# Taking the mean of the second layer norm into the gate and expert weights, and transposing the loaded expert rows as they are

## The chip, the core and the metric

One NeuronCore of one Trainium2 chip runs the whole program. The metric is the device time of one execution, in microseconds. The kernel was written in Bass, with hand-placed semaphores: every engine runs its own instruction list in order, and an instruction waits only where a `wait_ge` stands ahead of it.

## What is computed

Input x is 32 sequences of 256 rows of 128 channels. Cut to what matters here:

```python
h = tok(x)                                   # 7 taps: tanh(conv) gates, summed -> 32 x 250 x 128
h = h + attn(layernorm(h))                   # attention over 250 rows, softmax over the query axis
xf = layernorm(h)                            # second layer norm, (h - mean) * rstd
idx = argmax(xf @ Wg + bg)                   # one of 8 experts for each of the 8000 rows
out = h + (relu(xf @ W1[idx] + b1[idx]) @ W2[idx] + b2[idx])
```

where `layernorm(x) = (x - mean(x)) / sqrt(var(x) + 1e-5)` over the 128 channels, W1 is 8 x 128 x 256 and W2 is 8 x 256 x 128.

## The kernel before

**Part 1** takes the 32 sequences in 16 groups of two (500 rows, four tiles of 125). A software pipeline runs 20 steps: in step t the engines work on taps of group t, the rest of the taps and the sum of group t-1, the attention of group t-2, the read of attention and the second norm of group t-3 and the routing of group t-4. Six steps are written out, five loop turns of two steps follow, and the last four steps (s = 16 to 19) are written out again. In every step each engine has a fixed order of pieces, the `step` function of its block.

The second norm of a group: DVE adds the attention's read to the residual and writes `rows` (L869, `add_read`, which waits until the rows of two groups ago have been sent out), takes statistics (L875) and moments (L880), which land in two spare columns of `rows`, SHIFT and RSTD. POOL turns them into -mean*rstd and rstd in four small operations (`normal`, L506 to L511, called by `norm_h2`). ACT makes `xf` with scale and bias (L697), PE transposes it and multiplies by the gate weights `wg_s`, DVE picks the expert and the row's place (L887 to L941). POOL then waits for the place, and sends the 125 rows of each tile, with their columns SHIFT, RSTD and TOKEN, by four indirect DMAs to a DRAM buffer `routed` sorted by expert (L538, L541, `route`). After these four DMAs stands `norm_h` of the next step, which the attention of the group behind it needs.

**Part 2** runs 70 slots of 128 rows, each of one expert. SP loads a slot's rows into a ring of eight tiles `tl` (L427); ACT normalizes them to `xs` (L725); PE transposes (L1262), ACT copies to `xsT` (L720); PE multiplies by W1 of the expert (L1251); DVE computes `res` = row + b2 (L1007) and `hid` = product + b1 (L1009); PE transposes `hid` (L1267), ACT applies relu (L730); PE multiplies by W2 (L1275); DVE adds `res` (L995); POOL copies the token numbers (L575) and scatters the 128 finished rows by an indirect DMA (L580). `step2` of each engine writes these as a pipeline whose stages lag behind the load by 0 to 5 slots. The first 24 slots hold rows of the first 13 groups and start within the last steps of part 1: `slots_at(point)` runs a few `step2` steps (AT: 1, 1, 1, 1, 3, 3, 2, 2, 2) at places that each engine's `step` names. In step 17 these are, for PE, point 0 after `turn_m`, point 1 after `queries` and `keys`; for DVE, point 0 ahead of `place_ranks` and point 1 between `place_ranks` and `place_own`. After slot 19 SP writes eight padding tiles (L442), then loads slot 20 and the rest. From slot 24 on a loop runs eight slots a turn; PE and DVE load the expert numbers of a turn into registers first.

The lines that follow are the functions that the change touches.

Of the kernel before, what the change touches and what calls it, by code (L numbers as in the profile page):

```python
# [54 lines left out]
def audio_tower(nc, x, tok_w, wk, bk, wq, bq, wv, bv, w1, b1, w2, b2, wg, bg, out):  # L55
# [13 lines left out]
    ROW = D + 3  # L69
    SHIFT, RSTD, TOKEN = D, D + 1, D + 2  # L70
# [20 lines left out]
    with ctx:  # L91
# [58 lines left out]
        stats2 = sb("stats2", [128, TILES, 6])  # L150
        xf = sb("xf", [128, 2, TILES, 128])
# [38 lines left out]
        xs = sb("xs", [128, 2, 128])  # L190
# [13 lines left out]
        score_bank = [q_bank, k_bank]  # L204
        gate_out = turn_bank[0:HALF, 0:TILES * E].rearrange("p (j e) -> p j e", e=E)
# [75 lines left out]
        xs_ready = sem("xs_ready")  # L281
# [12 lines left out]
        CONSTS = 21  # L294
# [25 lines left out]
        LAST_LAG2 = 5  # L320
# [64 lines left out]
        def _(sp):  # L385
# [12 lines left out]
            sp.dma_start(w1_s[:, :, :], w1.rearrange("e d h -> d e h")).then_inc(late_in, 16)  # L398
# [60 lines left out]
        def _(pool):  # L459
# [8 lines left out]
            pool.memset(padding_rows[:, TOKEN:ROW].bitcast(UINT32), NOWHERE).then_inc(padding_made, 1)  # L468
            pool.memset(ones_bf[:, :], 1.0).then_inc(consts_made, 1)
# [33 lines left out]
            def normal(mean, var, moments_ready, steps, rstd_ready, g):  # L503

                pool.wait_ge(moments_ready, g.count(1, 1))
                pool.tensor_tensor(var, var, eps_s[0:HALF, :], ALU.add).then_inc(steps, 1)  # L506
                pool.tensor_tensor(mean, zero_s[0:HALF, :], mean, ALU.subtract).then_inc(steps, 1)
                pool.wait_ge(steps, g.count(3, 1))
                pool.tensor_tensor(var, var, power_s[0:HALF, :], ALU.pow).then_inc(steps, 1)
                pool.wait_ge(steps, g.count(3, 3))  # L510
                pool.tensor_tensor(mean, mean, var, ALU.mult).then_inc(rstd_ready, 1)  # L511

            def norm_h(g):
                normal(norm1[0:HALF, g.of(2), :, 0], norm1[0:HALF, g.of(2), :, 1], moments1_ready, norm1_steps,
                       rstd1_ready, g)
# [47 lines left out]
            def step2(t, s):  # L563
                if in_slots(s, 5):

                    pool.wait_ge(done_ready, t.count(1, -4))
                    pool.wait_ge(token_at_ready, t.count(1, -4))  # L567
                if in_slots(s, 4):

                    j = t + -4  # L570
                    if j.at_least(RING):
                        pool.wait_ge(done_out[j.of(OUTS)], j.uses(OUTS, 16))
                    if s == 4:
# [4 lines left out]
                if in_slots(s, 5):  # L578
                    j = t + -5
# [37 lines left out]
        def _(act):  # L617
# [98 lines left out]
            def step2(t, s):  # L716
                if in_slots(s, 1):
                    j = t + -1
# [8 lines left out]
                if in_slots(s, 3):  # L727
                    j = t + -3
# [59 lines left out]
        def _(dve):  # L788
# [83 lines left out]
            def stats_h2(g):  # L872
                dve.wait_ge(h2_ready, g.count(1, 1))
                for j in range(TILES):
# [3 lines left out]
            def moments_h2(g):  # L878
                for j in range(TILES):
                    ins = dve.bn_aggr(rows[0:HALF, g.of(2), j, SHIFT:SHIFT + 2], stats2[0:HALF, j, :])  # L880
# [105 lines left out]

            experts = Column(dve, 1, E - 1)

            def step2(t, s):
                if in_slots(s, 5):  # L990
                    j = t + -5
# [5 lines left out]
                if in_slots(s, 2):  # L997


                    j = t + -2  # L1000
                    if s == 2:
                        dve.wait_ge(table_ready, 1)
                        dve.wait_ge(late_in, 16 * (3 + HC))
# [11 lines left out]
            def step(t, s):  # L1015
                if in_groups(s, 3):
# [84 lines left out]
        def _(pe):  # L1101
# [141 lines left out]

            experts = Column(pe, 1, E - 1)

            def step2(t, s):
                if in_slots(s, 2):
                    j = t + -2
# [5 lines left out]
                if in_slots(s, 1):  # L1254
                    j = t + -1
                    if s == 1:
                        pe.wait_ge(table_ready, 1)
                        pe.wait_ge(late_in, 16 * (3 + HC))
# [4 lines left out]
                if in_slots(s, 3):  # L1263
                    j = t + -3
# [5 lines left out]
                if in_slots(s, 4):  # L1270
                    j = t + -4
# [10 lines left out]
            def step(t, s):  # L1282
                if s == 2:

                    pe.wait_ge(values_scaled, 2)
                    pe.wait_ge(consts_made, CONSTS + 1)
                if s == 19:
# [7 lines left out]
                if in_groups(s, 1):  # L1295
                    conv(t + -1, 4)
                if in_groups(s, 3):
# [17 lines left out]
                if s == 18:  # L1315
                    slots_at(5)
                if in_groups(s, 2):
# [55 lines left out]
```

## Time and profile before

| | |
|---|---|
| runs of the kernel | 410.27, 410.34 and 415.78 us, median 410.34 us |
| profiled execution, first to last instruction | 413.8 us |
| PE busy | 354.6 us (86%) |
| DVE, ACT, POOL busy | 283.6, 265.8, 285.1 us (69%, 64%, 69%) |
| costliest line on POOL | 64 indirect DMAs of L541 (77.4 us) and 70 of L580 (70.0 us) |
| the normalization that the change removes | L725 on ACT, 70 times, 33.9 us |

The span of 413.8 us is the profiled execution's own time; the page lists no time around it. Busy shares are means over two parts of the program with different limits, so what a change is worth has to be read in the stretch where it acts. A timeline row gives the start, the duration, engine and line, the tile written and those read, how many instructions were merged into it, and in brackets the engine's idle time ahead of it with what ended it.

### The profile page before, as it was taken

Reading aid. Unit: us, or ns where it says so; the run is one execution under the profiler, and the core shown is the slowest. Engines: PE = TensorE matmul, PEld = TensorE weight load, DVE = VectorE, ACT = ScalarE, POOL = GpSimd, SP = SyncE. Lnnn points to the kernel's source line nnn. Section 1 sums busy time; section 2 is a strip of 40 time slices with the busy share of each in tenths; the row PEclk is TensorE's granted clock in tenths of the full one; section 3 lists DMA queues with packets and bytes.
Section 4 is the critical chain, followed back from the end, with each engine's and each line's share of the span. In section 5 each row is a group of like instructions: output and inputs, shape, how many; then the busy total and the mean of one; then the engine's idle time right before and its main releaser. Section 6 shows DMA issues by size and latency. Waiting matters only on the chain. (4 is left out here: it accounts for less than half of the span.)

```text
span 413.8 us, 8428 instructions
## 1 busy us (share of the span) xinstructions
PE 354.6 (86%) x1921; PEld 250.9 (61%) x1922; DVE 283.6 (69%) x957; ACT 265.8 (64%) x727; POOL 285.1 (69%) x448
## 2 busy tenths in 40 slices
PE   7889988979979888897997998778868699999980
PEld 5355745646546565573664656557647498888870
DVE  1978887877966878786796687845663466666650
ACT  4567956857857677675785777638633466666640
POOL 2446348677694786866868478754788778888882
PEclk9999999999999999998998899959995989999996
DMA  7900001011110110110110001021132523333310
GB/s 202 331 25 29 0 27 51 18 36 26 34 45 13 38 36 22 45 26 25 29 30 18 15 11 26 14 68 26 44 82 66 139 79 91 84 96 88 100 45 0
DMA packets 31911, 22.53 MB, mean 54 GB/s; under 512 B 7315, under 2 KB 29526, under 8 KB 31760
## 3 DMA queue, kind: packets, MB, share of 16 engines
q1 hardware_dynamic: 24528, 13.90, 12.3%
q0 software_dynamic: 7360, 8.37, 7.1%
q8 instruction: 9, 0.15, 0.1%
q14 instruction: 14, 0.11, 0.1%
HBM read 13.29 MB, written 9.38 MB: 55 GB/s over the span
## 5 line engine op out<-in xcount | busy, mean ns | idle before, releaser
L1142 PE MATMUL conv_bank<-xT,tokw 128*128 128x500 f32 x224 | 113.2, 604 | 6.9 <-DVE prod L798 5.9
L541 POOL DMA_INDIRECT routed<-rows,row_at x64 | 77.4, 1209 | 23.6 <-issue 23.6
L798 DVE TENSOR_TENSOR prod<-conv_bank,xT 128x500 f32<-128x500 f32 x112 | 73.7, 669 | 19.9 <-ACT conv_bank L634 18.4
L580 POOL DMA_INDIRECT out_dram<-done_rows,token_at x70 | 70.0, 1000 | 12.9 <-issue 7.5
L634 ACT ACTIVATE conv_bank<-conv_bank 128x500 f32<-128x500 f32 x112 | 64.4, 576 | 13.5 <-PE conv_bank L1142 13.5
L526 POOL TENSOR_TENSOR prod<-prod 128x500 f32<-128x500 f32 x48 | 59.7, 1245 | 11.0 <-DVE prod L798 7.9
L1142 PEld LDWEIGHTS conv_bank<-xT,tokw 128*128 128x128 f32 x224 | 37.0, 192 | 29.0 <-issue 16.4
L642 ACT ACTIVATE m<-h_bank,norm 125x128 f32<-125x128 f32 x64 | 24.1, 456 | 23.7 <-POOL norm L511 23.7
L725 ACT ACTIVATE xs<-tl 128x128 f32<-128x128 f32 x70 | 33.9, 484 | 6.5 <-DMA tl<-routed 6.5
L1007 DVE TENSOR_TENSOR res<-tl,b_s 128x128 f32<-128x128 f32 x70 | 21.0, 300 | 23.1 <-PE conv_bank L1251 11.3
L660 ACT ACTIVATE qT<-q_bank,bq_s 128x500 f32<-128x500 f32 x16 | 10.9, 678 | 27.5 <-PE q_bank L1163 27.5
L697 ACT ACTIVATE xf<-rows 125x128 f32<-125x128 f32 x64 | 26.2, 483 | 0.0
L1156 PE MATMUL h_bank<-ident,m 125*128 125x125 f32 x64 | 10.7, 292 | 17.9 <-DVE hm L836 17.8
L1156 PEld LDWEIGHTS h_bank<-ident,m 125*128 125x128 f32 x64 | 7.0, 145 | 30.0 <-DVE hm L836 29.7
L538 POOL TENSOR_TENSOR next_token<-next_token,group_step 128x4 uint32<-128x4 uint32 x16 | 3.2, 198 | 31.0 <-DVE row_at L941 30.8
L1251 PE MATMUL conv_bank<-w_s,xsT 128*128 x66 | 22.4, 423 | 0.9 <-DVE table L983 0.5
L869 DVE TENSOR_TENSOR rows<-read_bank,hm 125x512 f32<-125x512 f32 x16 | 11.1, 692 | 16.5 <-DMA routed<-rows,row_at 15.7
L1219 PEld LDWEIGHTS turn_bank<-wg_s,xfT 128*125 128x125 f32 x128 | 15.2, 188 | 10.9 <-ACT xfT L705 10.9
L1275 PE MATMUL conv_bank<-w_s,hidT 128*128 x132 | 21.7, 290 | 0.0
L1163 PE MATMUL q_bank<-mT,wq_s 128*128 128x500 f32 x32 | 20.9, 739 | 0.9 <-ACT mT L652 0.9
L720 ACT ACTIVATE xsT<-conv_bank 128x128 f32<-128x128 f32 x33 | 9.1, 277 | 18.3 <-PE conv_bank L1262 18.2
L687 ACT ACTIVATE vs<-vb,rden 125x128 f32<-125x128 f32 x64 | 20.3, 391 | 0.7 <-DVE rden L862 0.6
(207 smaller groups left out, 893.0 us busy)
## 6 DMA issues: line engine op xcount, KB each, us to landing
tl<-routed SPq DMA_DIRECT2D x70, 65.5 KB, 1.9
x_in<-in_x_dram SPq DMA_DIRECT2D x16, 256.0 KB, 2.8
out_dram<-done_rows,token_at POOLq DMA_INDIRECT x70, 2.3
w_s<-in_L_ffn_W_dram SPq DMA_DIRECT2D x1, 1024.0 KB, 5.6
w_s<-in_L_ffn_W_dram SPq DMA_DIRECT2D x2, 512.0 KB, 7.1
b_s<-in_L_ffn_b_dram SPq DMA_DIRECT2D x1, 1024.0 KB, 8.9
routed<-rows,row_at POOLq DMA_INDIRECT x64, 3.3
routed<-padding_rows SPq DMA_DIRECT2D x9, 65.5 KB, 2.8
```

Source lines behind the costliest of these rows:

```text
L526: pool.tensor_tensor(prod[:, g.of(2), 0], prod[:, g.of(2), 0], prod[:, g.of(2), k], ALU.add)\
L541: pool.indirect_dma_start(out=routed, out_offset=bass.IndirectOffsetOnAxis(ap=row_at[0:HALF, g.of(2), j:j + 1], axis=0), in_=rows[0:HALF, ...
L580: pool.indirect_dma_start(out=out_rows, out_offset=bass.IndirectOffsetOnAxis(ap=token_at[:, j.of(RING):j.of(RING) + 1], axis=0), in_=done_ ...
L634: act.activation(bank, bank, ACT.Tanh).then_inc(conv_tanh, 1)
L642: ins = act.activation(m[0:HALF, g.of(2), j, :], tiles_of(h_bank)[:, j, :], ACT.Identity, bias=norm1[0:HALF, g.of(2), j, 0:1], scale=norm1 ...
L697: ins = act.activation(xf[0:HALF, g.of(2), j, :], rr[:, j, 0:D], ACT.Identity, bias=rr[:, j, SHIFT:SHIFT + 1], scale=rr[:, j, RSTD:RSTD + 1])
L725: act.activation(xs[:, j.of(2)], row[:, 0:D], ACT.Identity, bias=row[:, SHIFT:SHIFT + 1], scale=row[:, RSTD:RSTD + 1]).then_inc(xs_ready, 1)
L798: dve.tensor_tensor(prod[:, g.of(2), k].rearrange("p (b t) -> p b t", b=PER), w, xT[:, g.of(2), :, k:k + L], ALU.mult).then_inc(conv_mul, 1)
L1007: dve.tensor_tensor(res[:, j.of(RING)], tl[:, j.of(RING), 0:D], b2_s[:, bass.ds(e, 1), :].rearrange("p a d -> p (a d)"), ALU.add)
L1142: pe.matmul(conv_bank[n][:, 0:GT], tokw[:, k, :], xT[:, g.of(2), :, TAPS - 1:TX], start=True, stop=True).then_inc(conv_mm, 1)
L1251: pe.matmul(slot_bank(j)[:, D:D + H], xsT[:, j.of(2)], w1_s[:, bass.ds(e, 1), :].rearrange("p a h -> p (a h)"), start=True, stop=True)\
L1275: ins = pe.matmul(slot_bank(j)[:, D + H:2 * D + H], hidT[:, j.of(2), n * 128:(n + 1) * 128], w2_s[:, bass.ds(e, 1), n, :].rearrange("p a d ...
```

## The change

For each of the 8 experts, (h - mean) * rstd @ W1 equals rstd * (h @ (W1 - column mean of W1)), and likewise for the gate. The change takes the column means out of `w1_s` and `wg_s` once: PE multiplies them by a matrix filled with 1/128 (four products of 512 columns and one of 8), DVE subtracts the results. After that

- `norm_h2` on POOL has two operations (add eps, power) in place of four; the moments go to a tile of their own, `norm2`, and only rstd is written into `rows`, behind a wait for the rows sent two groups ago. `rows` loses the column SHIFT.
- ACT makes `xf` by a scale alone.
- In part 2 the step from `tl` to `xs` is gone: PE transposes `tl` itself, and `hid` becomes product * rstd + b1, in one DVE instruction with rstd as a scalar for each partition.
- All later stages of the slots move one step forward (lags 0 to 4 in place of 0 to 5), at the same points of the last steps.

```diff
-    ROW = D + 3
-    SHIFT, RSTD, TOKEN = D, D + 1, D + 2
+    ROW = D + 2
+    RSTD, TOKEN = D, D + 1
...
+        mean_bank = [q_bank, k_bank, read_bank]
+        CENTER = -(-E * H // 512)
-        LAST_LAG2 = 5
+        LAST_LAG2 = 4
...
+            pool.memset(mean_s[:, :], 1.0 / D).then_inc(consts_made, 1)
...
             def norm_h2(g):
-                normal(rows[0:HALF, g.of(2), :, SHIFT], rows[0:HALF, g.of(2), :, RSTD], moments2_ready, norm2_steps,
-                       rstd2_ready, g)
+                var = norm2[0:HALF, g.of(2), :, 1]
+                pool.wait_ge(moments2_ready, g.count(1, 1))
+                pool.tensor_tensor(var, var, eps_s[0:HALF, :], ALU.add).then_inc(norm2_steps, 1)
+                pool.wait_ge(norm2_steps, g.count(1, 1))
+                if g.at_least(2):
+                    pool.wait_ge(routed_out[g.of(2)], g.uses(2, 16 * TILES))
+                pool.tensor_tensor(rows[0:HALF, g.of(2), :, RSTD], var, power_s[0:HALF, :], ALU.pow)\
+                    .then_inc(rstd2_ready, 1)
...
                 for j in range(TILES):
-                    ins = act.activation(xf[0:HALF, g.of(2), j, :], rr[:, j, 0:D], ACT.Identity,
-                                         bias=rr[:, j, SHIFT:SHIFT + 1], scale=rr[:, j, RSTD:RSTD + 1])
+                    ins = act.activation(xf[0:HALF, g.of(2), j, :], rr[:, j, 0:D], ACT.Copy,
+                                         scale=rr[:, j, RSTD:RSTD + 1])
...
# ACT, step2
-                if in_slots(s, 0):
-                    j = t
-                    act.wait_ge(slot_loaded[j.of(RING)], j.uses(RING, 16, 16))
-                    row = tl[:, j.of(RING)]
-                    act.activation(xs[:, j.of(2)], row[:, 0:D], ACT.Identity, bias=row[:, SHIFT:SHIFT + 1],
-                                   scale=row[:, RSTD:RSTD + 1]).then_inc(xs_ready, 1)
...
# DVE
+            def center_experts():
+                for n in range(CENTER):
+                    dve.wait_ge(means_mm, n + 1)
+                    part = w1_s[:, :, :].rearrange("p e h -> p (e h)")[:, n * 512:(n + 1) * 512]
+                    dve.tensor_tensor(part, part, mean_bank[n % 3][:, :], ALU.subtract).then_inc(means_taken, 1)
+                dve.wait_ge(means_mm, CENTER + 1)
+                dve.tensor_tensor(wg_s[:, :], wg_s[:, :], mean_bank[CENTER % 3][:, 0:E], ALU.subtract)\
+                    .then_inc(means_taken, 1)
...
-                if in_slots(s, 2):
+                if in_slots(s, 1):
...
-                    dve.tensor_tensor(hid[:, j.of(2)], slot_bank(j)[:, D:D + H],
-                                      b1_s[:, bass.ds(e, 1), :].rearrange("p a h -> p (a h)"), ALU.add)\
-                        .then_inc(hid_ready, 1)
+                    dve.scalar_tensor_tensor(hid[:, j.of(2)], slot_bank(j)[:, D:D + H], tl[:, j.of(RING), RSTD:RSTD + 1],
+                                             b1_s[:, bass.ds(e, 1), :].rearrange("p a h -> p (a h)"), ALU.mult,
+                                             ALU.add).then_inc(hid_ready, 1)
...
             def step(t, s):
+                if s == 2:
+                    center_experts()
...
# PE
+            def mean_experts(parts):
+
+                pe.wait_ge(experts_in, 16)
+                pe.wait_ge(consts_made, CONSTS)
+                for n in parts:
+                    if n > 2:
+                        pe.wait_ge(means_taken, n - 2)
+                    pe.matmul(mean_bank[n % 3][:, :], mean_s[:, :],
+                              w1_s[:, :, :].rearrange("p e h -> p (e h)")[:, n * 512:(n + 1) * 512],
+                              start=True, stop=True).then_inc(means_mm, 1)
...
-                    pe.wait_ge(xs_ready, j.count(1, 1))
+                    pe.wait_ge(slot_loaded[j.of(RING)], j.uses(RING, 16, 16))
...
-                    pe.transpose(slot_bank(j)[:, 0:D], xs[:, j.of(2)], ident[:, :]).then_inc(xs_turned, 1)
+                    pe.transpose(slot_bank(j)[:, 0:D], tl[:, j.of(RING), 0:D], ident[:, :]).then_inc(xs_turned, 1)
...
# PE, step: at the start of s == 2, ahead of conv(1, 4)
+                    mean_experts(range(3))
...
                     conv(t + -1, 4)
+                if s == 2:
+                    mean_experts(range(3, CENTER))
+                    mean_gate()
...
+                if s == 2:
+                    pe.wait_ge(means_taken, CENTER + 1)
                 if in_groups(s, 2):
                     queries(t + -2)
```

## Rows read from the trace of the kernel before

**Rows 1.** Windows: stretch, busy time by engine, granted clock, DMA share, GB/s

```profile
340.00:360.00 20.00, 18.08 (x129) 16.28 (x129) 12.98 (x44) 13.11 (x44) 17.45 (x29) 1.00 0.32 87
268.00:280.00 12.00, 9.06 (x34) 6.33 (x34) 4.74 (x23) 4.68 (x12) 7.22 (x14) 0.57 0.29 66
```

**Rows 2.** Timeline: POOL and DVE around the scatters of part 2

```profile
328.14 0.99 POOL L580 DMA_INDIRECT out_dram<-done_rows,token_at  x1 [0.16 <-issue]
...
335.59 0.99 POOL L580 DMA_INDIRECT out_dram<-done_rows,token_at  x1 [0.48 <-POOL token_at L575]
...
401.71 0.29 DVE L995 TENSOR_TENSOR done_rows<-k_bank,res 128x128 f32<-128x128 f32 x1 [0.49 <-PE k_bank L1275]
...
405.05 0.97 POOL L580 DMA_INDIRECT out_dram<-done_rows,token_at  x1 [0.30 <-issue]
```

**Rows 3.** Timeline: PE's first product of a slot, within a loop turn and at its start

```profile
345.20 0.69 PE L1251 MATMUL read_bank<-w_s,xsT 128*128 x2 [1.00 <-issue]
...
360.20 0.65 PE L1251 MATMUL conv_bank<-w_s,xsT 128*128 x2
...
361.46 0.65 PE L1251 MATMUL conv_bank<-w_s,xsT 128*128 x2
```

**Rows 4.** Timeline: one step of part 1, PE's wait, and the cycle through POOL and DVE

```profile
155.32 0.65 PE L1156 MATMUL h_bank<-ident,m 125*128 125x125 f32 x4 [1.21 <-DVE hm L836]
...
161.69 0.16 DVE L941 CAST row_at<-row_sum 125x4 uint32<-125x4 f32 x1
...
162.00 0.20 POOL L538 TENSOR_TENSOR next_token<-next_token,group_step 128x4 uint32<-128x4 uint32 x1 [2.67 <-DVE row_at L941]
...
170.66 0.69 DVE L869 TENSOR_TENSOR rows<-read_bank,hm 125x512 f32<-125x512 f32 x1 [1.20 <-DMA routed<-rows,row_at]
```

**Rows 5.** Groups by line and form: count, then busy us and mean ns of one

```profile
L697 ACT ACTIVATE xf<-rows 125x128 f32<-125x128 f32 x64 | 26.2, 483 | 0.0
L687 ACT ACTIVATE vs<-vb,rden 125x128 f32<-125x128 f32 x64 | 20.3, 391 | 0.7 <-DVE rden L862 0.6
L843 DVE TENSOR_TENSOR vb<-read_bank,bv_s 125x512 f32<-125x512 f32 x16 | 11.0, 690 | 0.6 <-PE read_bank L1176 0.3
```

**Rows 6.** Timeline: the load of W1, then PE and DVE as step 2 begins

```profile
6.12 0.43 SPq L398 DMA_DIRECT2D w_s<-in_L_ffn_W_dram  x1
...
18.44 1.84 PE L1142 MATMUL conv_bank<-xT,tokw 128*128 128x500 f32 x4
...
19.57 0.38 DVE L829 BATCH_NORM_AGGREGATE norm<-stats 125x2 f32<-125x6 f32 x4
```

**Rows 7.** Timeline: steps 17 and 18, where the slots begin

```profile
276.45 0.17 DVE L941 CAST row_at<-row_sum 125x4 uint32<-125x4 f32 x1
...
277.80 1.78 PE L1169 MATMUL k_bank<-mT,wk_s 128*128 128x500 f32 x2
...
288.27 0.69 DVE L869 TENSOR_TENSOR rows<-read_bank,hm 125x512 f32<-125x512 f32 x1 [0.69 <-PE read_bank L1204]
...
290.36 0.20 POOL L506 TENSOR_TENSOR rows<-rows,eps_s 125x4 f32<-125x4 f32 x1 [5.68 <-DVE rows L880]
...
293.06 1.10 POOL L580 DMA_INDIRECT out_dram<-done_rows,token_at  x1 [0.60 <-POOL token_at L575]
```

**Rows 8.** Timeline: slot 20, the first load behind the padding tiles

```profile
328.53 0.49 ACT L725 ACTIVATE xs<-tl 128x128 f32<-128x128 f32 x1 [3.82 <-DMA tl<-routed]
...
329.08 0.33 PE L1262 MATMUL q_bank<-ident,xs 128*128 128x128 f32 x1 [3.53 <-ACT xs L725]
```

**Rows 9.** Timeline: POOL's copy of tokens beside two DVE instructions

```profile
343.57 0.29 DVE L1007 TENSOR_TENSOR res<-tl,b_s 128x128 f32<-128x128 f32 x1 [0.30 <-PE k_bank L1251]
...
343.61 0.29 POOL L575 TENSOR_TENSOR token_at<-tl,zero_u 128x1 uint32<-128x1 uint32 x1
...
357.43 0.42 DVE L1009 TENSOR_TENSOR hid<-read_bank,b_s 128x256 f32<-128x256 f32 x1
...
357.53 0.20 POOL L575 TENSOR_TENSOR token_at<-tl,zero_u 128x1 uint32<-128x1 uint32 x1
```

More of the change, by code:

```diff
@@ L150, in audio_tower @@
         stats2 = sb("stats2", [128, TILES, 6])
+        norm2 = sb("norm2", [128, 2, TILES, 2])
+        mean_s = sb("mean_s", [128, 128])
         xf = sb("xf", [128, 2, TILES, 128])
@@ L280, in audio_tower @@
         slot_loaded = [sem(f"slot_loaded{i}") for i in range(RING)]
-        xs_ready = sem("xs_ready")
+        experts_in = sem("experts_in")
+        means_mm = sem("means_mm")
+        means_taken = sem("means_taken")
         token_at_ready = sem("token_at_ready")
@@ L501, in _ @@
             pool.wait_ge(consts_made, CONSTS)
[L503 to L511, printed above, removed]
-            def norm_h(g):
-                normal(norm1[0:HALF, g.of(2), :, 0], norm1[0:HALF, g.of(2), :, 1], moments1_ready, norm1_steps,
-                       rstd1_ready, g)
-            def norm_h2(g):
-                normal(rows[0:HALF, g.of(2), :, SHIFT], rows[0:HALF, g.of(2), :, RSTD], moments2_ready, norm2_steps,
-                       rstd2_ready, g)
+            def norm_h(g):
+                mean, var = norm1[0:HALF, g.of(2), :, 0], norm1[0:HALF, g.of(2), :, 1]
+                pool.wait_ge(moments1_ready, g.count(1, 1))
+                pool.tensor_tensor(var, var, eps_s[0:HALF, :], ALU.add).then_inc(norm1_steps, 1)
+                pool.tensor_tensor(mean, zero_s[0:HALF, :], mean, ALU.subtract).then_inc(norm1_steps, 1)
+                pool.wait_ge(norm1_steps, g.count(3, 1))
+                pool.tensor_tensor(var, var, power_s[0:HALF, :], ALU.pow).then_inc(norm1_steps, 1)
+                pool.wait_ge(norm1_steps, g.count(3, 3))
+                pool.tensor_tensor(mean, mean, var, ALU.mult).then_inc(rstd1_ready, 1)
+            def norm_h2(g):
+                var = norm2[0:HALF, g.of(2), :, 1]
[6 more added lines that the diff above has]
+                    .then_inc(rstd2_ready, 1)
             def sum_tap(g, k):
@@ L563, in step2 @@
             def step2(t, s):
-                if in_slots(s, 5):
-                    pool.wait_ge(done_ready, t.count(1, -4))
-                    pool.wait_ge(token_at_ready, t.count(1, -4))
                 if in_slots(s, 4):
-                    j = t + -4
+                    pool.wait_ge(done_ready, t.count(1, -3))
+                    pool.wait_ge(token_at_ready, t.count(1, -3))
+                if in_slots(s, 3):
+                    j = t + -3
                     if j.at_least(RING):
                         pool.wait_ge(done_out[j.of(OUTS)], j.uses(OUTS, 16))
-                    if s == 4:
+                    if s == 3:
                         pool.wait_ge(hid_ready, 1)
@@ L577, in step2 @@
                                        zero_u[:, 0:1], ALU.add).then_inc(token_at_ready, 1)
-                if in_slots(s, 5):
-                    j = t + -5
+                if in_slots(s, 4):
+                    j = t + -4
                     pool.indirect_dma_start(
@@ L873, in stats_h2 @@
                 dve.wait_ge(h2_ready, g.count(1, 1))
+                if g.at_least(2):
+                    dve.wait_ge(rstd2_ready, g.count(1, -1))
                 for j in range(TILES):
@@ L879, in moments_h2 @@
                 for j in range(TILES):
-                    ins = dve.bn_aggr(rows[0:HALF, g.of(2), j, SHIFT:SHIFT + 2], stats2[0:HALF, j, :])
+                    ins = dve.bn_aggr(norm2[0:HALF, g.of(2), j, :], stats2[0:HALF, j, :])
                 ins.then_inc(moments2_ready, 1)
@@ L996, in step2 @@
                         .then_inc(done_ready, 1)
[L997 to L1001 removed]
+                if in_slots(s, 1):
+                    j = t + -1
+                    if s == 1:
                         dve.wait_ge(table_ready, 1)
[L1003 removed]
+                        dve.wait_ge(late_in, 16 * (2 + HC))
                     e = experts.of(j)
@@ L1242, in turn_table, with mean_gate @@
                 ins.then_inc(table_turned, 1)
+            def mean_experts(parts):
[7 more added lines that the diff above has]
+                              start=True, stop=True).then_inc(means_mm, 1)
+            def mean_gate():
+                pe.wait_ge(weights_in, 16 * 8)
+                pe.wait_ge(means_taken, CENTER - 2)
+                pe.matmul(mean_bank[CENTER % 3][:, 0:E], mean_s[:, :], wg_s[:, :], start=True, stop=True)\
+                    .then_inc(means_mm, 1)
             experts = Column(pe, 1, E - 1)
             def step2(t, s):
-                if in_slots(s, 2):
-                    j = t + -2
+                if in_slots(s, 1):
+                    j = t + -1
                     e = experts.of(j)
@@ L1269, in step2 @@
                     ins.then_inc(hid_turned, 1)
-                if in_slots(s, 4):
-                    j = t + -4
+                if in_slots(s, 3):
+                    j = t + -3
                     e = experts.of(j)
```

29 lines of the change are left out of this document (14 added, 15 removed).

## The prediction, made before the changed kernel was timed

> **What bounds the kernel now.** I read the windows first, then the timeline of each part, then the groups by line for prices; the chain of waits stops early, at POOL's last scatters.
>
> Part 2 is bound by POOL. In 340 to 360 us POOL is busy 17.45 of 20 us, PE 18.08, ACT 13.11 [rows 1]. PE looks fuller, but POOL sets the end: from the scatter of slot 19 at 335.59 to that of slot 69 at 405.05 lie 50 slots in 69.46 us, 1.39 us each, and the last result was finished at 401.71, before its scatter at 405.05 [rows 2]. PE needs 1.26 us for a slot within a loop turn and 1.00 us more at the turn's start: 8 x 1.26 + 1.00 = 11.08 for eight slots, again 1.39 each [rows 3]. So two engines stand at the same pace, and ACT's is not among them.
>
> Part 1 goes round a cycle: row_at on DVE releases POOL's next_token (0.31 us later), four indirect DMAs follow and must land before add_read, 8.97 us after row_at (161.69 to 170.66); behind it come the attention of the next group and its places. POOL had idled 2.67 us for row_at [rows 4]. Work on POOL between norm_h and that wait is not on the cycle; nor is ACT's xf.
>
> **The change part by part.**
>
> *Part 1, steady steps.* norm_h2 loses two operations of about 0.20 us, the price of its first [rows 7], and four xf instructions fall from 0.483 to about 0.391 us, the price of a Copy with a scale [rows 5]: 0.4 us on POOL, 0.37 on ACT a group. The first lengthens POOL's wait for row_at (2.67 us [rows 4]); the second ends in front of a read that waits for the DMA landing with 1.20 us idle on DVE. I take 0. If that cover were gone it would be 0.77 x 14 groups = 10.8 us of gain; that is the bound. The new wait ahead of the power asks for rows that add_read of the same group had already waited for: 0. The memset of `mean_s` stands among constants needed only in step 2, and a row is 4 of 524 bytes shorter: 0.
>
> *The centring, in step 2.* This lies in the open. W1's load, with a semaphore of its own, is issued at 6.12, 13 us ahead of its use [rows 6]: 0. PE's first free place is after conv(1,3). The row at 18.44 holds four passes in 1.84 us, 0.42 apart, the last 0.58 long [rows 6]; so the first mean starts at 19.28. Three means of two passes (0.43 each for 512 columns) run to 21.86, conv(1,4) to 22.70, the fourth mean to 23.56; its result is there at 23.7. DVE's subtraction has the form of L843, 0.69 us [rows 5]: the fourth ends at 24.4, the gate's at 24.6 with 0.2 for its 8 columns. Behind it on DVE, in order, is moments_h(0), which ran at 19.57 [rows 6]: 24.6 - 19.57 = 5.0 us late. POOL's norm, ACT's m, PE's turn_m, and by mul(1,2) also conv(1,5), wait for DVE, so the whole pipeline moves by 5.0. Bounds: 4 x 0.69 + 0.2 = 3.0 if PE's means were all hidden; upward a stretch at the lower clock (below). I take 5.0.
>
> *The slots' beginning, steps 17 and 18.* The lags are one shorter at the same points, so hid(0) moves on DVE from point 2 to point 1, between place_ranks(13) and place_own(13). It waits there for layer1(0), which now stands behind queries and keys on PE. Keys ended at 277.80 + 1.78 = 279.58 [rows 7]. Slot 0's transpose, moved ahead of them, adds 0.3 (0.33 is the row of one [rows 8]); the product takes 0.65 [rows 3], so 280.5. res and hid (0.29 and 0.42, starts 0.2 apart) end near 281.3, and the three place operations put row_at at 281.7, not 276.45 [rows 7]. By the 8.97 of [rows 4] add_read(15) cannot start before 290.7, while it ran at 288.27: +2.4. POOL's norm_h2(15), at 290.36 after 5.68 us idle [rows 7], moves with it. From there POOL was nearly without gaps up to the load of slot 20, and I get back 0.4 for two operations, 0.2 for token_at(0), which now fits the idle time, and 0.45 of the 0.60 wait at 293.06 [rows 7]: +2.4 - 1.05 = +1.35. Bounds: -1.05 if row_at is not late enough to matter, +2.4 if nothing comes back.
>
> *Slot 20.* Its load lies behind the padding tiles and POOL's token copies; PE and then POOL idle for it. Without xs PE starts at the landing: from ACT's start at 328.53 to PE's at 329.08 are 0.55 us saved [rows 8]. POOL has that much idle time to give (328.14 to 335.59 for three scatters of 1.39 leaves 3.3 [rows 2]).
>
> *The steady slots.* ACT loses 0.48 us a slot and POOL none; PE has the same products and transposes. 0. `hid` becomes a multiply and add; its price is unknown. Below: the 0.42 of the present form [rows 9]. Above: twice that, were the two operations taken in turn. DVE's three instructions (0.29, 0.42, 0.29) would then fill 1.42 us, just over 1.39, and 50 slots would cost 1.5 us, or more if PE's next transpose waited for it. I take 0.42, since the element count and sources are the same.
>
> Sum against the profiled 413.8: +5.0 + 1.35 - 0.55 = +5.8, so 419.6. That execution lies 3.5 above the median of the runs, 410.34, so the same step from there gives 416.1, 1.4% slower. About 2%, 8.2 us, is what a measurement of this kernel can tell from no change: 402.1 and 418.5 are the marks.
>
> *A rule against it.* At 343.61 token_at, started just behind `res` (two SBUF tensors), took 0.29; at 357.53, inside `hid` (a PSUM and an SBUF tensor), 0.20 [rows 9]. If the new `hid`, with its scalar from SBUF, hindered POOL as `res` does, token_at would lose at most 0.42 where it falls into `hid`, a third of 51 slots (0.42 of 1.26): on average half, 51/3 x 0.21 = 3.6 us, at most 7.1. The Trainium skill's page "SBUF — State Buffer", section "SBUF: two separate sides", says that DVE and GpSimd share a port pair, held exclusively by whichever starts first, a DVE operation with two SBUF inputs counting against a GpSimd one that reads SBUF. The two rows agree. Whether a per-partition scalar counts as an input is what they can't tell; without it the sum stays 416.1, with it 419.7.
>
> **The rivals.**
> 1. *The cheaper norm shortens the group cycle.* Were POOL's norm_h2 or ACT's xf on it, 410.3 + 5.8 - 10.8 = 405.3, faster. Against: the 2.67 us wait. Below 402.1 only if the centring is hidden as well (400.3).
> 2. *The centring is partly hidden and the slots start on time:* 3.0 - 1.05 - 0.55 = +1.4, 411.7. For: the lower bounds of two terms. Against: DVE's order puts all five subtractions ahead of moments_h(0), and hid(0) ahead of place_own(13).
> 3. *`hid` hinders POOL* or takes long: 419.7, to 423.2 at the bound, slower. It decides from about 2.4 us on, 0.05 a slot.
> 4. *The clock falls more often.* In 268 to 280 us the granted clock was 0.57 [rows 1], between the 1.2 and 2.4 GHz levels, after PE had waited for DVE. One stretch more costs up to 12 x 0.43 = 5.2 us: 421.3. For: a new PE gap of about 1.7 us (23.9 to 25.6) in step 2, and all later steps shifted. Against: PE's usual wait for hm, 1.21 us [rows 4], is not much shorter and comes in every step.
> 5. *The slots get faster since ACT is freed.* Only if xs set their pace: but POOL's 1.39 stands, so 410.3 + 5.0 + 1.35 - 0.55, the forecast again.
>
> **How the numbers follow.** Forecast with its own range 413 to 418.5: 0.55 (5 included). Rival 1: 0.08. Rival 2: 0.13. Rival 3: 0.10. Rival 4: 0.14. The range 411 to 421 leaves out rival 1 and the far ends of 3 and 4, about 0.17. Slower by over 2%: most of 3 and 4, 0.20. Faster by over 2%: a quarter of rival 1, 0.02, and 0.01 for what I don't see. Within 2%: 0.77.
>
> **What would show it.** Right: moments_h(0) near 24.6; equal times between row_at in the loop; row_at of group 13 some 5 us later relative to place_ranks, and add_read(15) waiting for the DMA, not for PE; scatters still 1.39 apart from slot 20 on; ACT's busy time down by some 40 us (70 x 0.49 + 64 x 0.09) without effect. Wrong: step 2 delayed by much less than 5, a shorter group cycle, scatters over 1.42 apart, token_at longer beside `hid`, or another count of stretches at the lower clock than before.

## The result and the profile after

The changed kernel takes 422.17 us, the median of four runs (420.65 to 423.09), beside 412.07 us for the kernel before on the same chip. The ratio is 1.0215, interval 1.0139 to 1.0291. Measured again on another chip, beside three of its variants, it is 1.0168 (1.0121 to 1.0216; medians 421.95 and 414.41). So the change costs some 7 us: slower, and not by clearly more than 2%. The forecast was 416.1, 1.4% slower. 422.17 lies 1.2 us beyond the end of its range, 411 to 421; 1.0215 and 1.0168 times its base of 410.34 are 419.2 and 417.2.

The profiled execution has a span of 421.1 us where the one before had 413.8, 7.3 more. Two lines of its page, busy time by engine and the scatters' group:

```profile
PE 359.8 (85%) x1931; PEld 253.3 (60%) x1932; DVE 289.1 (69%) x962; ACT 238.4 (57%) x657; POOL 281.3 (67%) x417
...
L588 POOL DMA_INDIRECT out_dram<-done_rows,token_at x70 | 70.0, 1000 | 13.1 <-issue 7.8
```

ACT is busy 27.4 us less than before (265.8), POOL 3.8 us less, and the span is longer: what was taken away had not set the time. Where the 7.3 us lie is read from a few instructions, which I used as marks in the traces of all kernels: moments_h(0) on DVE, row_at of group 0 and of group 12, and the scatters of slots 0, 16, 23 and 69. The marks are starts; the table gives the us between them, each from one profiled execution, and the number of long turns among the five distances from an odd group's row_at to the next, 1 to 2 up to 9 to 10 (17.2 us or 18.2 to 19.3).

```
                        start to  moments  row_at 0  row_at 12  scatter  scatter  scatter  long
                        moments   to       to        to         0        16       23       turns
                                  row_at 0 row_at 12 scatter 0  to 16    to 23    to 69
before                    19.57    40.48   203.24     29.77     35.08    12.97    63.94     3
after                     24.07    40.47   203.73     31.72     36.18    12.04    64.28     4
e1 no centring            19.91    40.48   201.64     29.60     36.34    12.37    64.17     2
e2 late hid               23.91    40.47   203.20     29.40     35.13    11.91    64.45     3
e3 both                   19.13    40.48   201.59     29.42     35.22    11.97    64.08     2
e4 before, centred        24.19    42.15   201.21     31.66     35.15    12.72    63.86     2
changed again             24.80    40.46   201.17     31.70     36.26    12.65    64.34     2
v1 centring spread        19.90    40.48   202.98     29.60     35.41    12.39    64.06     4
v2 centring later         19.83    42.85   202.71     27.81     35.08    14.02    64.06     3
e5 work given back        24.60    40.47   199.93     29.99     36.48    11.90    64.38     1
f1 changed, filled        24.60    41.32   198.04     31.01     36.39    14.02    64.22     0
f2 before, filled         19.56    41.33   198.03     29.87     35.25    14.20    63.69     0
v4 spread, filled         19.30    41.32   198.02     29.49     35.13    14.68    64.17     0
v5 filled from step 5     19.68    40.47   197.80     29.82     35.24    15.39    64.20     0
```

Before to after: +4.50 ahead of moments_h(0), 0 to row_at 0, +0.49 through the loop, +1.95 and +1.10 where the slots begin, -0.93 about slot 20, +0.34 in the steady slots; behind the last scatter -0.14.

The timeline of the changed kernel at these places (PE, DVE and POOL, many rows left out):

```profile
18.93 1.02 PE L1266 MATMUL q_bank<-w_s,mean_s 128*128 128x512 f32 x2
...
19.98 0.69 DVE L995 TENSOR_TENSOR w_s<-w_s,q_bank 128x512 f32<-128x512 f32 x1 [0.81 <-PE q_bank L1266]
...
23.40 0.69 DVE L995 TENSOR_TENSOR w_s<-w_s,q_bank 128x512 f32<-128x512 f32 x1 [1.01 <-PE q_bank L1266]
24.00 0.15 DVE L997 TENSOR_TENSOR wg_s<-wg_s,k_bank 128x8 f32<-128x8 f32 x1
24.07 0.37 DVE L831 BATCH_NORM_AGGREGATE norm<-stats 125x2 f32<-125x6 f32 x4
...
281.09 2.02 PE L1178 MATMUL q_bank<-mT,wq_s 128*128 128x500 f32 x2
...
281.27 0.19 DVE L928 TENSOR_TENSOR place<-turn_bank,base 125x32 f32<-125x32 f32 x1 [1.02 <-PE turn_bank L1246]
...
282.90 1.87 PE L1184 MATMUL k_bank<-mT,wk_s 128*128 128x500 f32 x2
...
284.56 1.00 PE L1283 MATMUL conv_bank<-w_s,xsT 128*128 x2
...
285.72 0.29 DVE L1020 TENSOR_TENSOR res<-tl,b_s 128x128 f32<-128x128 f32 x1 [4.26 <-PE conv_bank L1283]
285.93 0.48 DVE L1022 SCALAR_TENSOR_TENSOR hid<-conv_bank,tl,b_s 128x256 f32<-128x256 f32 x1
...
286.83 0.17 DVE L945 CAST row_at<-row_sum 125x4 uint32<-125x4 f32 x1
...
296.08 0.69 DVE L871 TENSOR_TENSOR rows<-read_bank,hm 125x512 f32<-125x512 f32 x1 [3.23 <-DMA routed<-rows,row_at]
...
298.42 0.30 PE L1294 MATMUL conv_bank<-ident,tl 128*128 128x128 f32 x1 [4.00 <-DVE done_rows L1008]
...
299.99 1.09 POOL L588 DMA_INDIRECT out_dram<-done_rows,token_at  x1 [0.17 <-POOL token_at L583]
...
304.79 0.30 POOL L546 TENSOR_TENSOR next_token<-next_token,group_step 128x4 uint32<-128x4 uint32 x1 [0.48 <-DVE row_at L945]
...
412.49 0.97 POOL L588 DMA_INDIRECT out_dram<-done_rows,token_at  x1 [0.30 <-issue]
```

Three things are to be seen. The five subtractions stand in a row on DVE and end right in front of moments_h(0), 4.5 us later than in [rows 6] (stats_h(0), just ahead of them, started 0.35 us earlier than before, so 4.85 of delay). In step 17 DVE starts the places of group 13 at 281.27 and stands still for 4.26 us, for layer1(0), before it goes on; row_at comes at 286.83 and add_read(15), four DMAs later, waits 3.23 us for them where it waited for PE in [rows 7]. And PE waits 4.00 us behind that, for done_rows(0), which stands behind add_read(15) on DVE: this last wait the prediction did not have.

### The profile page after: what moved, and what is told of

It is laid out like the page before. It is cut to its first block and busy times, and to the rows that moved or that the text cites. A ratio compares the mean times of both kernels' runs of the same rounds, so it can differ in the third digit from the quotient of the medians.

```text
span 421.1 us, 8364 instructions
## 1 busy us (share of the span) xinstructions
PE 359.8 (85%) x1931; PEld 253.3 (60%) x1932; DVE 289.1 (69%) x962; ACT 238.4 (57%) x657; POOL 281.3 (67%) x417
## 5 line engine op out<-in xcount | busy, mean ns | idle before, releaser
L668 ACT ACTIVATE qT<-q_bank,bq_s 128x500 f32<-128x500 f32 x16 | 10.8, 678 | 29.3 <-PE q_bank L1178 29.3
L1178 PE MATMUL q_bank<-mT,wq_s 128*128 128x500 f32 x32 | 22.5, 792 | 0.5 <-ACT mT L660 0.5
L705 ACT ACTIVATE xf<-rows 125x128 f32<-125x128 f32 x64 | 20.2, 390 | 0.0
L1307 PEld LDWEIGHTS conv_bank<-w_s,hidT 128*128 128x128 f32 x132 | 19.5, 212 | 0.0
```

Of the source, the lines that this page charges most:

```text
L1178: pe.matmul(q_bank[:, 0:GT], wq_s[:, :], mT[:, g.of(2)].rearrange("p j t -> p (j t)"), start=True, stop=True).then_inc(q_mm, 1)
L1307: ins = pe.matmul(slot_bank(j)[:, D + H:2 * D + H], hidT[:, j.of(2), n * 128:(n + 1) * 128], w2_s[:, bass.ds(e, 1), n, :].rearrange("p a d ...
```

## The experiments

Theory: the loss is two separate shifts of one pipeline, the centring in the open in step 2 and hid(0) held ahead of the places in step 17; what the change removes was hidden. Rivals: slack behind step 2 swallows the centring; the freed ACT and POOL time is worth something; the lower clock makes the loss.

### The centring left out, and hid(0) put late

e1 drops the mean products and the subtractions:

```
 DVE   if s == 2:
-          center_experts()
 PE    if s == 2:
-          mean_experts(range(3)) ... mean_experts(range(3, CENTER)); mean_gate()
```

> The changed kernel without its centring: the five mean products and the five subtractions of step 2 are left out, so the second norm's mean is not removed; everything else as changed. Theory (the centring lies in the open and shifts everything behind it): moments_h(0) back near 19.3 instead of 24.07, row_at of group 0 near 60 instead of 64.54, and the time 4.5 to 5.0 us under the changed kernel's, about 417.5. Rival (the pipeline has slack after step 2 that swallows most of the 5 us, and the loss lies at the start of the slots): less than 2 us comes back, above 420.

415.51 us, 1.0040 of the kernel before (1.0009 to 1.0070). From the 1.0168 of the changed kernel, measured on another chip, that is 1.3%, 5.3 us: the theory. The table has it in one column: 24.80 and 24.07 against 19.91, and nothing given back behind it.

e2 moves one point of DVE's order:

```
 place_ranks(t + -4)
-if s == 17:
-    slots_at(1)
 ...
 place_rows(t + -4)
+if s == 17:
+    slots_at(1)
```

> The changed kernel with one point of VectorE's order moved: in step 17 res(0) and hid(0) stand behind place_rows(13) instead of between place_ranks(13) and place_own(13). Theory (VectorE's wait for layer1(0) holds back the places of group 13, and with them the four indirect DMAs, add_read(15) and the first scatter): row_at of group 13 comes some 4.8 us earlier beside place_ranks, add_read(15) no longer waits 3.23 us for the DMA, and the time falls by 2 to 3 us, to about 419.5. Rival (the start of the slots is held by PE and POOL anyway; or the place operations only change seats with hid, and the next wait takes over): under 1 us.

420.14 us, ratio 1.0133 (1.0086 to 1.0181), so 0.35% or 1.5 us under the changed kernel, with intervals that overlap; by that alone it would be open. Its trace:

```profile
280.47 0.19 DVE L928 TENSOR_TENSOR place<-turn_bank,base 125x32 f32<-125x32 f32 x1 [0.91 <-PE turn_bank L1246]
...
281.21 0.17 DVE L945 CAST row_at<-row_sum 125x4 uint32<-125x4 f32 x1
...
284.99 0.29 DVE L1020 TENSOR_TENSOR res<-tl,b_s 128x128 f32<-128x128 f32 x1 [3.60 <-PE conv_bank L1283]
...
293.08 0.69 DVE L871 TENSOR_TENSOR rows<-read_bank,hm 125x512 f32<-125x512 f32 x1 [1.16 <-PE read_bank L1219]
```

row_at follows place_ranks after 0.74 us instead of 5.56, and add_read(15) waits for PE again, not for the DMA. In the table row_at 12 to scatter 0 falls from 31.72 to 29.40 and scatter 0 to 16 from 36.18 to 35.13: 3.4 us.

> Both edits: no centring (the mean is not removed), and hid(0) behind place_rows(13). Theory (two separate shifts of one pipeline, which add): 7 to 8 us under the changed kernel, about 414.5 to 415, and so within 1% of the kernel before; below it by up to 1.6 us if the savings of POOL and of slot 20 are real. Rival (both are one loss seen twice, or the missing part is the lower clock): not more than the larger of the two alone.

411.95 us, 0.9932 (0.9901 to 0.9962). By the ratios that is 9.8 us under the changed kernel, where the two edits alone gave 5.3 and 1.5: the two losses add, within what the ratios can tell, and neither alone gets this far. The place of hid is worth, by the ratios, 1.5 us (changed to e2) or 4.5 (e1 to e3), by the rows 3.5 and 1.7, counted to scatter 23; e2 to e3 is 2.0%, 8.3 us, where the rows of the centring say 4.78 and one long turn less 1.61. So the sizes are known to 2 or 3 us from the ratios, and the rows are the finer measure. e3 came out 1.2 us below the band that I gave, and it lacks the centring, so it is no version to use.

That the rows give hid's place 3.5 us in one pair and 1.7 in the other goes with the clock of step 17. In e1 the product of `queries`, 2.02 us long in the changed kernel, took 1.08, and DVE stood still for layer1(0) for 2.38 us instead of 4.26:

```profile
274.92 1.08 PE L1176 MATMUL q_bank<-mT,wq_s 128*128 128x500 f32 x2
...
277.43 0.29 DVE L1020 TENSOR_TENSOR res<-tl,b_s 128x128 f32<-128x128 f32 x1 [2.38 <-PE conv_bank L1281]
```

The granted clock in 275 to 278 us of e1 is 1.00; in 281 to 286 of the changed kernel it is 0.56. Kernels should therefore be set side by side at like clock. With `queries` at 2.02 and the same pattern of falls, row_at 12 to scatter 0 takes 31.72 and 31.70 with hid(0) early and 29.40 and 29.42 (e2, e3) with it late; with `queries` at 1.08, 29.60 and 29.99 (e1, e5) and 27.81 (v2). So the early hid(0) costs 1.8 to 2.3 us ahead of scatter 0, and whether the clock is low there moves either kind by about as much.

### The centring added to the kernel before

The blocks of step 2 alone, with their constant and semaphores; norm, xs and the order stay:

> The kernel before with the centring block of step 2 alone added (PE's means, VectorE's subtractions, the same places); norm, slots and order stay as before. Its output is the reference's, since a centred weight changes nothing for a row whose mean is already removed. Theory: the kernel before plus 4.5 to 5.0 us, about 415 to 417. Rival (the centring costs more than its own 5 us because the stretches at the lower clock move or grow): plus 7 us or more. Rival (the slack swallows it): under plus 2 us.

419.87 us beside 414.98, 1.0095 (1.0061 to 1.0129): 3.9 us by the ratio, 4.9 by the medians, and 24.19 against 19.57 in the table. Its 42.15 and 31.66 in the columns behind go with the clock: the granted clock was 0.57 in 60 to 64 us of this execution and 0.50 in 276 to 288. The centring alone, without any other part of the change, costs about what the prediction said.

### The same centring in other places

v2 keeps PE's order and puts the subtractions behind moments_h(0) and mul(1,2); hid(0) is late as in e2:

```
 DVE, s == 2:
-    center_experts()
     moments_h(0); mul(1, 2)
+    center_experts()
     mul(1, 3) ...
```

> The changed kernel with hid(0) behind place_rows(13), and in step 2 the five subtractions behind moments_h(0) and mul(1,2) instead of ahead of them; PE's order is unchanged. Theory (only VectorE's own order made the 5 us; behind mul(1,2) they fall partly into its 1.55 us wait for m): moments_h(0) near 19.3, and 1.5 to 3 us of the 5 are saved, 1.003 to 1.010 of the kernel before. Rival (PE's queue, which waits for the subtractions before its fourth mean, its fifth convolution and the queries, carries the delay on): no gain over the late hid alone, 1.013.

418.27 us, 1.0072 (1.0039 to 1.0106). Its trace:

```profile
19.83 0.38 DVE L831 BATCH_NORM_AGGREGATE norm<-stats 125x2 f32<-125x6 f32 x4
...
24.62 0.15 DVE L997 TENSOR_TENSOR wg_s<-wg_s,k_bank 128x8 f32<-128x8 f32 x1
...
25.87 0.68 DVE L838 TENSOR_TENSOR hm<-h_bank,m 125x512 f32<-125x512 f32 x1
```

moments_h(0) is on time, and the delay shows up as 42.85 instead of 40.48 behind it: 2.4 us stay, some 2.3 are saved. DVE's order made half of the 4.75.

v1 keeps only the gate's 8 columns in step 2 and takes a piece of W1 in each of steps 5, 6, 7 and 16 (two steps more are written out for it); hid(0) is late here too:

```
+CENTER_AT = (5, 6, 7, 16)
 PE:   read(t + -3)
+      if s in CENTER_AT: mean_part(CENTER_AT.index(s))
 DVE:  mul(t + -1, 4)
+      if s in CENTER_AT: center_part(CENTER_AT.index(s))
       add_read(t + -3)
```

> The changed kernel with hid(0) behind place_rows(13), and the centring spread: the gate's mean product and subtraction alone stay in step 2, in front of read; one 512-column piece of W1 each in steps 5, 6, 7 and 16, the product behind read on PE, the subtraction in front of add_read on VectorE, where that waits for the DMA. Two more steps are written out instead of looped. Its output is the reference's. Theory (the same centring costs nothing under a wait): moments_h(0) back near 19.3, and the time as without any centring and with hid late, 0.993 of the kernel before, between 0.988 and 1.000. Rival (PE's 0.86 us and VectorE's 0.69 push that step instead of filling the wait): 0.7 to 1.5 us for each of four pieces, 1.000 to 1.008.

413.65 us, 0.9984 (0.9946 to 1.0021): the loss is gone, with the full computation. It lies 0.5% above e3, with intervals that overlap a little; two long turns more in its execution are 1.4 us of that. Two of its pieces:

```profile
68.78 0.69 DVE L999 TENSOR_TENSOR w_s<-w_s,q_bank 128x512 f32<-128x512 f32 x1 [0.60 <-PE q_bank L1264]
...
69.83 0.69 DVE L872 TENSOR_TENSOR rows<-read_bank,hm 125x512 f32<-125x512 f32 x1 [0.36 <-DMA routed<-rows,row_at]
...
85.14 0.69 DVE L999 TENSOR_TENSOR w_s<-w_s,q_bank 128x512 f32<-128x512 f32 x1 [0.63 <-PE q_bank L1264]
85.89 0.69 DVE L872 TENSOR_TENSOR rows<-read_bank,hm 125x512 f32<-125x512 f32 x1
```

The subtraction lies in the time in which add_read waited for the DMA (1.20 us in [rows 4]); the next row_at follow at 16.36 and 17.16 us, as without it. It is the same instruction as in step 2, at the same 0.69 us, once in the open and once for nothing.

### The removed work given back

e5 puts an ACT instruction of xs's size back for every slot and one POOL instruction into each second norm, where the change had taken out two, with results that nobody reads:

```
 ACT:  if in_slots(s, 0):
+          act.wait_ge(slot_loaded[j.of(RING)], j.uses(RING, 16, 16))
+          act.activation(idle_xs, row[:, 0:D], ACT.Identity, bias=row[RSTD], scale=row[RSTD])
 POOL: norm_h2
+          pool.tensor_tensor(idle_norm, zero_s, zero_s, ALU.subtract)
```

> The changed kernel with the work it saved put back as work that nothing reads: an ACT instruction of the size of the old xs for each of the 70 slots (waiting for the slot's load as xs did, but nothing waits for it), and one POOL instruction more in each second norm. Theory (both were hidden): no change against the changed kernel of the same chip, within 1 us, with ACT busy some 34 us more. Rival (the freed ACT and POOL time was worth something, and the change lost more elsewhere): 2 us or more slower.

421.53 us, 1.0182 (1.0134 to 1.0229), beside 1.0168 for the changed kernel on the same chip: no difference, to within some 3 us by the intervals. Its page has ACT back where it was before:

```profile
PE 354.4 (85%) x1931; PEld 251.2 (60%) x1932; DVE 289.1 (69%) x962; ACT 265.9 (64%) x727; POOL 283.4 (68%) x433
```

So 27 us of ACT's time, put back where nothing waits for them, cost nothing that these runs can tell.

> The changed kernel itself, on the same chip as its variants, so that they can be set against it. Theory: its ratio to the kernel before lies again near 1.0215, and about 1.75% above the variant without the centring (1.004). Rival: a part of that ratio was the chip and the executions; then it lies near 1.015, as the terms worked out from the rows (5.0 and 0.8 us) would give.

It gave the 1.0168 used above, nearer to the rival's 1.015 than to 1.0215: a part of the first ratio was the chip and the executions.

### PE's waits filled

The loop's distances vary between executions, and so rival 4 of the prediction was still open. Two turns of one execution of e1, windows of 2 us (PE, PEld, DVE, ACT and POOL busy, then the granted clock), and PE's waits in them:

```profile
86.00:88.00 2.00, 0.79 (x5) 0.41 (x4) 1.67 (x5) 1.80 (x5) 1.71 (x3) 1.00 0.44 131
88.00:90.00 2.00, 1.07 (x4) 0.50 (x2) 1.88 (x9) 1.07 (x2) 1.76 (x2) 0.73 0.00 0
90.00:92.00 2.00, 2.00 (x8) 1.21 (x7) 0.87 (x3) 0.00 (x0) 1.21 (x3) 0.50 0.00 0
...
122.00:124.00 2.00, 0.65 (x4) 0.42 (x4) 1.72 (x6) 1.38 (x4) 1.92 (x2) 1.00 0.44 131
124.00:126.00 2.00, 1.52 (x8) 0.97 (x9) 2.00 (x9) 0.80 (x2) 1.54 (x3) 1.00 0.00 0
126.00:128.00 2.00, 2.00 (x6) 0.89 (x5) 0.85 (x5) 1.19 (x3) 0.73 (x2) 1.00 0.00 0
```

```profile
87.58 0.65 PE L1169 MATMUL h_bank<-ident,m 125*128 125x125 f32 x4 [1.22 <-DVE hm L838]
89.16 2.04 PE L1155 MATMUL conv_bank<-xT,tokw 128*128 128x500 f32 x2 [0.93 <-DVE prod L800]
...
122.90 0.65 PE L1169 MATMUL h_bank<-ident,m 125*128 125x125 f32 x4 [1.21 <-DVE hm L838]
124.48 1.11 PE L1155 MATMUL conv_bank<-xT,tokw 128*128 128x500 f32 x2 [0.93 <-DVE prod L800]
```

The waits are the same; in one turn the clock falls to 0.50, the 1.2 GHz level, and conv takes 2.04 us, in the other it stays at 1.00 and conv takes 1.11. The first turn lasts 19.26 us, the second 17.20. Products that nobody reads were laid into these waits:

```
+def fill(g, parts):
+    pe.matmul(q_bank[:, 0:parts * L], ident, xT[:, g.of(2), 0:parts, TAPS - 1:TX], start=True, stop=True)
 conv(t + -1, 6)
+if s is None or 3 <= s <= 16: fill(t + -1, 2)
 turn_m(t + -2)
+if (s is None or 3 <= s <= 15) and t.of(2) == 0: fill(t + -1, 1)
 conv(t, 0)
```

> The changed kernel with products on PE that nothing reads, laid into its two waits of each step of part 1: 500 columns in front of turn_m (which waits 1.2 us for hm), 250 more in front of conv(t,0) in every second step (0.93 us for a product of VectorE). Theory (turns of 18.4 to 19.3 us instead of 17.2 between two row_at are those in which the granted clock falls to 0.50 after just these two waits, 1.2 to 2.1 us for each, in 2 to 4 of 6 turns; a PE that does not stand still keeps its clock): all six turns near 17.2, row_at of group 0 to group 12 in 198 to 199 us instead of 201.2 to 203.7, and 2 to 5 us under the changed kernel, 1.005 to 1.013 of the kernel before. Rival (the clock falls for the pipeline's start and the handover, not for these waits; or the products push the step): the same turns, 0 to +3 us.

> The kernel before with the same products in its two waits. Theory (the falls of the clock are a trait of both kernels, and not of the change): 2 to 5 us under the kernel before, 0.988 to 0.995, with less spread between executions. Rival (the change brought them; the kernel before has them only by chance): within 1 us of the kernel before.

f1, the changed kernel: 419.07 us, 1.0081 (1.0050 to 1.0113). f2, the kernel before: 412.31 us, 0.9913 (0.9878 to 0.9949). In both no turn is long, and row_at 0 to 12 takes 198.04 and 198.03 us. f1's windows over two neighbouring distances between row_at:

```profile
141.00:158.00 17.00, 16.59 (x88) 10.87 (x87) 13.28 (x46) 12.64 (x34) 12.93 (x18) 1.00 0.12 31
158.00:174.00 16.00, 15.10 (x79) 9.66 (x78) 13.04 (x45) 11.39 (x31) 11.00 (x14) 1.00 0.12 31
```

So the falls in the loop belong to both kernels; without them each is about 0.9% faster, and they don't make the difference between the two. The filled kernels lose some of the gain elsewhere: f2 is 5.2 us faster than the kernel before between row_at 0 and 12, but 0.85 slower ahead of it and 1.2 about slot 20 (14.20 for 12.97). The falls of steps 17 and 18 lie behind the filling and stay. With those of the loop gone f1 stands 6.8 us above f2 by the medians, and the table gives 5.04 for the centring, +1.14, +1.14 and -0.18 about the slots' beginning, and +0.53 in the steady slots: 7.7 in the two profiled executions.

> The changed kernel with hid(0) behind place_rows(13), the centring spread over steps 5, 6, 7 and 16, and the products in PE's waits in the other steps. Its output is the reference's. Theory: the centring and the held places cost nothing, and the turns stay at 17.2: 0.985 to 0.993 of the kernel before, and 0 to 1 us under the kernel before with the same products. Rival (the savings of the change are worth nothing once the clock is the same): equal to the kernel before with the products, or 1 us above.

v4: 411.46 us, 0.9902 (0.9865 to 0.9938): 0.85 us under f2, with intervals that overlap. A change mended in both places is worth nothing that these runs can tell; the 1% is the filling. With the clock held, v4's loop, which has three of the four pieces of the centring in it, takes 198.02 us, as in f1 and f2: the spread centring costs nothing there.

v5 starts the filling at step 5 instead of 3:

> The version with hid(0) late, the centring spread and PE's waits filled, without the filling of steps 3 and 4, in which add_read waits for no DMA: with it row_at of group 0 lay 0.84 us later behind moments_h(0) (41.32 instead of 40.48) in all three filled kernels. Theory (these 0.84 are the filling itself, in the open): 40.48 again, and 0.8 us less, 0.988 of the kernel before. Rival (without the filling the clock falls there once, for 1.2 to 2.1 us): 42 or more, 0.990 to 0.994. Its output is the reference's.

409.77 us, 0.9888 (0.9866 to 0.9910). 40.47 is back in the table: the 0.84 us were the filling itself. By its ratio v5 is the fastest full version, 1.1% under the kernel before, but its interval overlaps those of v4 and f2, and in its profiled execution 15.39 about slot 20 for v4's 14.68 takes most of the gain back.

## Why the prediction was right and where it missed

**Centring, +5.0: right.** 4.75 on average (24.36 over the six kernels with the centring in front, 19.61 over the eight others). The subtractions took the 0.69 of [rows 5], the products followed each other after 0.85. moments_h(0) was forecast at 24.6 and ran at 24.07 and 24.80.

**Steady part 1, 0: right.** 198.04 against 198.03 with the clock held, for the shorter norm and xf (0.390 us, forecast 0.391). Rival 1, the shorter cycle, is out; its bound of 10.8 us was never near.

**The slots' beginning, +1.35: mis-sized, it is +3.05** (1.95 and 1.10; 1.14 and 1.14 in f1 and f2). Its first half, up to scatter 0, held, with help from the clock. row_at of group 13 came 10.38 us later than before, 5.40 of them beyond the 4.98 of group 12 (forecast 5.25); add_read(15) came 27.81 us after row_at 12 instead of 24.98, +2.83 for the forecast +2.4. The rest of that is 0.15 at row_at, where layer1(0) took 1.00 us instead of 0.65, and 0.28 on the way to add_read, 9.25 us instead of 8.97. From add_read(15) to scatter 0 were 3.91 us instead of 4.79, 0.88 saved. The forecast had built on the 1.78 us of `keys` in [rows 7], a time at the lower clock, and the clock was low there again: where it was not, in e1 and e5, row_at of group 13 came 3.35 and 3.73 us late beside group 12 and not 5.40. That this number fits is in part luck. The step that failed is the next sentence, that from there POOL was nearly without gaps. PE waited 4.00 us for done_rows(0) and ran on at the lower clock, as the window behind it shows, the places of group 14 came late, and POOL waited 0.48 us for their row_at and lost more around it: 1.10 to scatter 16. I had said where the first stall goes and not what stands behind add_read on DVE. e2 shows both halves: 29.40 and 35.13. The second does not depend on the falls: in all five kernels with hid(0) early PE waits 3.31 to 4.00 us for done_rows(0) and scatter 0 to 16 takes 36.18 to 36.48 us; in the nine others that wait is not there, and it takes 35.08 to 35.41.

```profile
298.00:302.00 4.00, 3.58 (x17) 3.28 (x18) 1.86 (x9) 1.26 (x4) 3.38 (x6) 0.63 0.11 33
```

**Slot 20, -0.55: of the right sign, size not settled.** -0.93 in the first pair, -0.18 in f1 and f2, and the filled kernels, which come to it earlier, take 14.02 to 15.39 us for this stretch; what sets it is open. PE now starts on the landing:

```profile
335.66 0.33 PE L1294 MATMUL q_bank<-ident,tl 128*128 128x128 f32 x1 [2.15 <-DMA tl<-routed]
```

**Steady slots, 0: nearly.** +0.34 over 46 slots in the first pair, +0.53 in f1 and f2. `hid` takes 0.48 us instead of 0.42, well under the bound of 0.84, and that is not the cause: a token_at that starts inside `hid` takes 0.206 us on average (10 of 46), as before (0.205, 13). One that starts inside `res` takes 0.237, and that now happens 11 times instead of 3. The clearest are those that start within 0.05 us behind: four behind `res` took 0.28, four behind `hid` 0.21; one of each:

```profile
363.45 0.29 DVE L1020 TENSOR_TENSOR res<-tl,b_s 128x128 f32<-128x128 f32 x1 [0.30 <-PE read_bank L1283]
363.50 0.28 POOL L583 TENSOR_TENSOR token_at<-tl,zero_u 128x1 uint32<-128x1 uint32 x1
...
374.71 0.48 DVE L1022 SCALAR_TENSOR_TENSOR hid<-read_bank,tl,b_s 128x256 f32<-128x256 f32 x1
374.74 0.21 POOL L583 TENSOR_TENSOR token_at<-tl,zero_u 128x1 uint32<-128x1 uint32 x1
```

Eight more starts inside `res`, at 0.03 us each, are 0.25 of the 0.34; in f1 and f2, with 9 and 5 of them, it is some 0.24 of the 0.53. That is worked out, not tried alone, and the rest is open. The rule weighed ahead of the result, from the Trainium skill's page "SBUF — State Buffer", section "SBUF: two separate sides", agrees with both pairs of rows in direction if a scalar per partition is not counted as an SBUF input of DVE's: the question left open then. Rival 3 is out.

**Rivals 2, 4 and 5.** Rival 2 needed both lower bounds; the centring was not partly hidden. The falls of rival 4 are real, in the loop at 1.0 to 2.1 us each smaller than the 5.2 that I allowed, and there no more frequent after the change (2 and 4 in two executions, 3 before); the one at 298 to 302 is new, and comes with the early hid(0). Rival 5's freed ACT time could be filled again at no price that e5 shows.

**The sum.** 4.75 + 3.05 - 0.93 + 0.34 = 7.2 stands against 5.8 forecast. The base was low as well: 410.34 was the median of three runs, with the fourth it is 412.07, and 5.8 more from there are 417.9. ACT's two groups lost the 40 us forecast (33.9 of xs, 6.0 of xf), but its busy time fell by 27.4 only: instructions that follow closely overlap in the records, and the groups of ACT before the change add up to some 306 us where it was busy for 265.8.

## What to carry to other kernels

Work done once still has a price of its place: four subtractions of 0.69 us and the products that feed them cost 4.75 us in front of the instruction that starts the pipeline, and nothing measurable in front of one that waits for a DMA. When a lag is shortened, look at each engine's own order for what now stands behind the earlier wait, follow the stall past the first engine that it reaches (DVE, four DMAs, add_read, then PE and POOL again), and move the waiting instruction behind what others need. Before a saving is counted, ask whether putting the work back would cost anything; here 27 us of ACT could be put back at no price that showed. And set single executions side by side only where the clock was the same.

## What I had not expected

Waits of 1.2 and 0.9 us on PE, the same in every second step, are followed by the lower clock in some executions of a step and not in others: 0 to 4 long turns of five, and so a part of the spread between executions of one kernel. The Trainium skill's page "TensorE: Matmul & The Clock Gate", section "Part 1: The HAM clock gate (the "warmup" mystery)", says that the number of products that a kernel runs at the lower clock as it starts differs from run to run. These traces show the like in the middle of a kernel, and within one run. Products of 500 and 250 columns that nobody reads, laid into these waits, removed all of the long turns, and either kernel became 0.9% faster. That is more than the whole change is worth after both mends: v4 stands 0.2% under f2, within the intervals.
